# Streaming the experts' gate and up weights from DRAM and loading them into the array, in a routed macaron block

## The chip, the cores and the metric

One core of one Trainium2 chip. The metric is the device time of one execution in microseconds (us), as the median of the runs shown.

## What is computed

Three layers on 1024 rows (tokens) of 256 float32 values: a routed feed-forward layer, an attention-like layer (two mixes of a row with the row before it, with projections), and the same routed layer again with the same weights. This change is about the routed layer. Cut to what matters:

```python
def routed(flat):                                # 1024 x 256
    scores = sqrt(softplus(flat @ router_w.T))   # 1024 x 32
    idx = top_k(scores + expert_bias, 4)
    topv = scores[idx] / sum(scores[idx])
    probs = zeros(1024, 32); probs[token, idx] = topv
    out = 0
    for wg, wu, wd, p in experts:                # 32 of them, inner width 128
        g = clip(flat @ wg.T, -7, 7)
        u = clip(flat @ wu.T, -7, 7)
        out += p[:, None] * (silu(g) * u @ wd.T)
    return out + shared_expert(flat)             # the same form, without p
x = x + 0.5 * routed(layernorm(x))
x = x + attention(layernorm(x))
x = x + 0.5 * routed(layernorm(x))
```

The kernel computes each expert only for the tokens that chose it.

## The kernel before

A token with one of its four choices is a slot; there are 4096. The slots are sorted by expert and cut into 32 tiles of 128. A tile can hold slots of several experts, so the work is a list of 63 **pairs** of a tile and an expert: in each pair either the tile or the expert steps on by one, so the tile's number is the pair's number less its expert's. The list is made on the chip. It is packed into words of four 5-bit numbers (`e_tab` for experts, `t_tab` for tiles), and an engine that needs one loads a word into a register (`words_of`, for eight pairs at a time) and addresses memory with it. `mixture(f)` (f = 0, 1 for the two routed layers) exists once on each engine; order between engines is kept by semaphores written out by hand.

**Front of `mixture`.** From the chosen experts, one-hot arrays are made in fp16: `tile_1h` (line 1146, VectorE), `tile_n` = `tile_1h` times the token's number (line 1149, VectorE), `tile_k` (line 402, GpSimd) and `place_1h` in two halves (line 1152, VectorE). TensorE multiplies them (`invert`, line 533), which gives `x_row`, the token of each slot (line 1162). Then GpSimd's queue gathers the 32 tiles by indirect DMA from `n_dram` into a ring `xs` of four places (line 411).

**One pair j, before.** TensorE transposes the gathered tile (`turn_x`, line 557, for the first 32 pairs only); ScalarE copies it out into `xsT_all` (`keep_x`, line 835) and, once for every pair, copies the pair's tile again into `xsT` (`copy_x`, line 849). `gate_up` (line 577): two matmuls, each with one half of the tile's transposed rows as the loaded operand and 256 columns of gate and up weights as the moving one, out of `w_gu`, which holds all 33 experts on chip. VectorE clips (line 1214), ScalarE takes the silu (line 857), VectorE multiplies and masks with `owned`, the slots that belong to this expert (line 1220). TensorE transposes the result (`turn_hid`, line 586), ScalarE copies it (`copy_hid`, line 853), `down` (line 591) multiplies with `w_d`, and VectorE adds it to the tile's sum (`add_y`, line 1238). One iteration of `pairs` on TensorE issues, for pair j: `turn_hid(j)`, `turn_x` of tile j + 4, a wait for the clip of pair j + 1, `gate_up(j + 3)`, `down(j)`. 28 iterations have a `turn_x`, 32 have none; the last three downs alternate with the shared expert's (line 612). Once 32 pairs are through, GpSimd's queue scatters a finished tile per pair to `y_dram` (line 419).

**SyncE's queue** loads x, then the weights: eight experts ahead of the stored rows, the rest in groups, the last eight and the attention's weights (nine pieces) each behind a wait for `y_added`. After the scatters it loads the expert outputs of each token tile t (`load_outputs`, line 319), in the first layer into four places.

**Weighing** the four outputs of a token: a matmul per choice with a diagonal of probabilities (`weigh`, line 659; eight passes a tile) and an add on VectorE (line 1297); ScalarE makes the diagonals (line 978). In the second layer tile 1 goes to GpSimd and tile 3 to VectorE (`combine`, line 1284, four instructions a tile).

**Between the layers.** `shared_gate_up(1, 0)` (line 501) stands on TensorE ahead of `value(1, ...)` (line 718), whose sums end the attention; `warm` (line 471) are matmuls that only keep the array busy.

## Time and profile before

| | us |
|---|---|
| median of three runs | 432.22 (430.40 to 432.44) |
| the profiled execution, its own time | 430.71 |
| its span, first to last instruction | 429.0 |
| TensorE busy | 394.9 (92% of the span) |
| VectorE busy | 279.2 (65%) |
| ScalarE busy | 214.1 (50%) |
| GpSimd busy | 167.9 (39%) |
| granted TensorE clock, mean | 0.968 of full speed |

How to read it: PE is TensorE's matmuls, PEld its weight loads, which run beside them; DVE is VectorE, ACT ScalarE, POOL GpSimd, SP SyncE; a q behind a name is that engine's queue of instructions. In the program's text a float32 matmul is one instruction, in the trace two passes, each with its own load of 128 columns; a transpose is one pass. Matmuls are pipelined, so the time from start to start, not the duration of one, is what a pass costs. "arena" is the memory that most of the tiles named here share, "bank" is PSUM. The chain of waits is the work that ended last, followed back from the end of the program.

### The profile page before, as it was taken

To read this page: it belongs to the slowest core of one execution; us is meant where nothing else is said; L and a number is where in the kernel's file an instruction comes from. 1 tells how busy PE (TensorE), PEld (TensorE's weight loads), DVE (VectorE), ACT (ScalarE), POOL (GpSimd) and SP (SyncE) were. 2 spreads that over 40 slices of the span, in tenths; PEclk is the share of its full clock that TensorE was granted. 3 is DMA by queue.
4 is the path that set the end of the run, shared out by engine and by line. 5 is a ranking of instruction groups with operands and counts; after the bars stand their busy time and mean duration, and the time that the engine had idled before them with its cause. 6 is when DMAs were issued, how large, how long until landed. Compare 5 with 4: busy or idle time off the path is not lost.

```text
span 429.0 us, 8004 instructions
## 1 busy us (share of the span) xinstructions
PE 394.9 (92%) x2234; PEld 314.4 (73%) x2234; DVE 279.2 (65%) x780; ACT 214.1 (50%) x607; POOL 167.9 (39%) x184
## 2 busy tenths in 40 slices
PE   5996999999999797889999999966999999999977
PEld 5776788888888675355478657835888888888775
DVE  5478388888888625966335405588388888888613
ACT  1320577775556733556713433131377776556550
POOL 7005755522767506511202020102765630766720
PEclk9996799999999999999999999998699999999989
DMA  7975396550222282000000100010232320222275
GB/s 242 402 270 220 98 302 216 193 191 24 100 92 94 86 307 86 2 1 0 0 2 0 49 2 0 2 50 0 86 89 75 87 63 0 101 86 100 101 284 218
DMA packets 19434, 46.32 MB, mean 108 GB/s; under 512 B 3648, under 2 KB 7872, under 8 KB 19392
## 3 DMA queue, kind: packets, MB, share of 16 engines
q1 hardware_dynamic: 13248, 29.03, 18.9%
q0 software_dynamic: 6144, 16.79, 12.3%
q8 instruction: 20, 0.33, 0.3%
q14 instruction: 22, 0.18, 0.2%
HBM read 34.27 MB, written 11.53 MB: 107 GB/s over the span
## 4 chain that ended last, share of the span: by engine, by line
PE 79%; DVE 9%; DMA 7%; issue 2%; ACT 1%; POOL 1%; SPq 0%; DVEq 0%; ACTq 0%; POOLq 0%
PE bank L577 26%; PE bank L591 13%; PE bank L711 6%; PE bank L718 6%; PE bank L659 5%; PE bank L679 4%; PE bank L557 3%; PE bank L687 3%; PE bank L586 3%; DMA arena<-y_rows 3%; PE bank L501 2%; DMA arena<-n_rows,x_row 2%; DVE arena L1152 1%; PE bank L471 1%; PE bank L492 1%
## 5 line engine op out<-in xcount | busy, mean ns | idle before, releaser
L577 PE MATMUL bank<-w_gu,arena 128*128 x504 | 132.5, 386 | 0.1
L577 PEld LDWEIGHTS bank<-w_gu,arena 128*128 128x128 f32 x504 | 87.8, 195 | 12.2 <-ACT arena L849 0.6
L419 POOL DMA_INDIRECT y_rows<-arena,y_row x64 | 62.6, 978 | 54.1 <-DVE arena L1238 47.7
L411 POOL DMA_INDIRECT arena<-n_rows,x_row x64 | 62.6, 978 | 46.0 <-PE bank L557 32.8
L591 PE MATMUL bank<-w_d,arena 128*128 x252 | 75.5, 382 | 0.1
L1214 DVE TENSOR_SCALAR arena<-bank 128x256 f32<-128x256 f32 x126 | 53.4, 424 | 29.2 <-PE bank L577 28.7
L1238 DVE SCALAR_TENSOR_TENSOR arena<-arena,again,bank 128x256 f32 x126 | 60.6, 481 | 16.4 <-issue 7.7
L849 ACT COPY arena<-arena 128x256 f32 x126 | 51.0, 404 | 16.2 <-ACT arena L835 15.9
L853 ACT COPY arena<-bank 128x128 f32<-128x128 f32 x126 | 33.4, 265 | 51.1 <-PE bank L586 51.1
L591 PEld LDWEIGHTS bank<-w_d,arena 128*128 128x128 f32 x252 | 47.3, 190 | 8.1 <-issue 2.0
L1220 DVE SCALAR_TENSOR_TENSOR arena<-arena,owned 128x128 f32<-128x128 f32 x126 | 44.0, 349 | 3.1 <-ACT arena L857 0.7
L397 POOL TENSOR_TENSOR rstd<-var_eps,neg_half 128x4 f32<-128x4 f32 (+1 forms) x11 | 11.2, 1024 | 77.5 <-DVE var_eps L1048 56.1
L471 PE MATMUL bank<-upper,ones 128*128 128x128 bf16 x424 | 30.6, 241 | 8.8 <-DVE x_tok L1270 4.9
L857 ACT ACTIVATE arena<-arena 128x128 f32<-128x128 f32 x126 | 38.4, 305 | 0.0
L471 PEld LDWEIGHTS bank<-upper,ones 128*128 128x128 bf16 x424 | 29.0, 110 | 10.3 <-DVE x_tok L1270 5.7
L586 PE MATMUL bank<-ident,arena 128*128 128x128 f32 x126 | 34.4, 273 | 0.0
L718 PE MATMUL bank<-w_val,arena 128*128 128x256 f32 x128 | 28.1, 379 | 0.0
L711 PE MATMUL bank<-arena,w_key 128*128 128x512 f32 x64 | 27.8, 593 | 0.0
L718 PEld LDWEIGHTS bank<-w_val,arena 128*128 128x128 f32 x128 | 24.3, 190 | 3.6 <-issue 0.5
L557 PE MATMUL bank<-ident,arena 128*128 128x128 f32 x128 | 26.0, 287 | 0.9 <-DMA arena<-n_rows,x_row 0.9
L835 ACT COPY arena<-bank 128x256 f32<-128x256 f32 x64 | 23.8, 372 | 3.6 <-PE bank L557 3.6
L679 PE MATMUL bank<-arena,w_sq 128*128 128x512 f32 x48 | 21.2, 594 | 2.3 <-DVE arena L1319 2.3
(167 smaller groups left out, 484.0 us busy)
## 6 DMA issues: line engine op xcount, KB each, us to landing
w_gu<-in_wgu SPq DMA_DIRECT2D x16, 512.0 KB, 6.5
arena<-y_rows SPq DMA_DIRECT2D x16, 512.0 KB, 6.0
w_d<-in_wd SPq DMA_DIRECT2D x16, 256.0 KB, 7.1
n_rows<-n_tok SPq DMA_DIRECT2D x4, 512.0 KB, 5.9
w_sq<-in_wsq SPq DMA_DIRECT2D x5, 256.0 KB, 2.9
x_tok<-in_x SPq DMA_DIRECT2D x2, 512.0 KB, 4.1
arena<-n_rows,x_row POOLq DMA_INDIRECT x64, 2.8
w_key<-in_wkey SPq DMA_DIRECT2D x2, 512.0 KB, 3.8
```

The costliest lines, as they stand in the source:

```text
L411: nc.gpsimd.indirect_dma_start(out=xs[:, s % XRING, :], out_offset=None, in_=n_dram, in_offset=bass.IndirectOffsetOnAxis(ap=x_row[:, s:s + ...
L419: nc.gpsimd.indirect_dma_start(out=y_dram, out_offset=bass.IndirectOffsetOnAxis(ap=y_row[:, s:s + 1], axis=0), in_=y_all[:, s, :], in_offs ...
L471: pe.matmul(bank[b][:, 0:P], ones[:], upper[:], start=True, stop=True)
L577: mm = pe.matmul(bank[2 + u % 2][:, 0:2 * I], xsT[:, u % 2, k, :], w_gu[:, bass.ds(e, 1), k, :], start=(k == 0), stop=(k == KD - 1))
L586: pe.transpose(bank[4][:, 0:P], hid[:, u % 2, :], ident[:]).then_inc(hid_turned, 1)
L591: pe.matmul(bank[Y_BANKS[u % 4]][:, 0:D], hidT[:, u % 2, :], w_d[:, bass.ds(e, 1), :], start=True, stop=True) \
L711: mm = pe.matmul(bank[KEY_BANKS[n % 4]][:], w_key[:, k, b * P:(b + 1) * P], xc[:, 1, k, :], start=(k == 0), stop=(k == KD - 1))
L718: mm = pe.matmul(bank[b0 + t // 2][:, t % 2 * D:(t % 2 + 1) * D], kkT[:, c, t * P:(t + 1) * P], w_val[:, c, :], start=(c == 0), stop=(c == ...
L849: nc.scalar.copy(xsT[:, u:u + 1], xsT_all[:, bass.ds(t, 1)]).then_inc(xsT_copied, 1)
L1214: nc.vector.tensor_scalar(guc[:, u, :], bank[2 + u % 2][:, 0:2 * I], -ALPHA, ALPHA, ALU.max, ALU.min).then_inc(clipped, 1)
L1220: nc.vector.scalar_tensor_tensor(out=hid[:, u % 2, :], in0=sg[:, u % 2, :], scalar=owned[:, bass.ds(j, 1)], in1=guc[:, u, I:2 * I], op0=AL ...
L1238: nc.vector.scalar_tensor_tensor(out=y_t, in0=y_t, scalar=again[:, bass.ds(j, 1)], in1=bank[Y_BANKS[u]][:, 0:D], op0=ALU.mult, op1=ALU.add ...
```

## The change

- `w_gu` becomes a ring of eight places; SyncE loads the gate and up weights of each pair (256 KB) from DRAM, with the expert's number as a register in the DMA's address (`load_gate_up`), in both layers. Pairs 0 to 2 are loaded as soon as the list is there, 3 to 7 each behind a `turn_x`, later ones when `gate_up` of eight pairs before has freed the place. The weights lie in DRAM so that one expert's are contiguous. The shared expert has its own tile; all of `w_d` is loaded at the start. The attention's pieces are queued between the pairs' loads from pair 12 on.
- `gate_up` has the weights as loaded operand and the tile's rows (from `xsT_all`, at a register's address) as the moving one: four matmuls of 128 columns instead of two of 256. Its result is already transposed, so `turn_hid`, `copy_hid` and `copy_x` go. The product on VectorE loses its mask (a plain multiply); ScalarE masks the output of `down` instead (`mask_y`), and `add_y` adds that.
- `xs` gets eight places and its own memory.
- `tile_n` is made by ScalarE, in eight instructions, one a token tile.
- In the first layer VectorE combines tiles 2 and 6, in the second 3 and 6; the order of adds, statistics and mixes around them changes.
- `shared_gate_up(1, 0)` moves behind `value(1, ...)`: one half in the place of 30 `warm` matmuls, the other behind `logits(1, 2)`.

```diff
-XRING = 4
+XRING = 8
+WRING = 8
-GROUP, PIECE = 8, 2
+PIECE = 4
+ATTN_FROM = 12
-DVE_SUMS = ((), (3,))
-PE_SUMS = ((0, 1, 2, 3, 4, 5, 6, 7), (0, 2, 4, 5, 6, 7))
+DVE_SUMS = ((2, 6), (3, 6))
+PE_SUMS = ((0, 1, 3, 4, 5, 7), (0, 2, 4, 5, 7))
-        w_gu = sb("w_gu", [P, E + 1, KD, 2 * I])
+        sh_gu = sb("sh_gu", [P, KD, 2 * I])
+        w_gu = sb("w_gu", [P, WRING, KD, 2 * I])
...
+            def load_gate_up(f):
+                sp.wait_ge(pairs_ready, f + 1)
+                for j in range(NPAIR):
+                    if j % FIELDS == 0:
+                        word = nc.values_load_multi_w_load_instructions(
+                            e_tab[0:1, bass.ds(j // FIELDS, 1)], ...)[1][0]
+                    e = (word >> (FIELD * (j % FIELDS))) & ((1 << FIELD) - 1)
+                    if j >= WRING:
+                        sp.wait_ge(gu_done, f * NPAIR + j - WRING + 1)
+                    elif j >= LEAD:
+                        sp.wait_ge(xs_turned, f * ST + j - LEAD + 1)
+                    sp.dma_start(w_gu[:, j % WRING].rearrange("p k c -> p (k c)"),
+                                 wgu[bass.ds(e, 1)].rearrange("a p k c -> p (a k c)")).then_inc(gu_in[j % WRING], 16)
+                    n = (j - ATTN_FROM) // 2
+                    if f == 0 and (j - ATTN_FROM) % 2 == 0 and 0 <= n < ATTN_PIECES:
+                        sp.dma_start(*pieces[n]).then_inc(attn_in, 16)
...
                 def gate_up(j, u, e):
-                    due = pe.lower_val(j + (f * (NPAIR + 1) + 1))
-                    for k in range(KD):
-                        mm = pe.matmul(bank[2 + u % 2][:, 0:2 * I], xsT[:, u % 2, k, :], w_gu[:, bass.ds(e, 1), k, :],
-                                       start=(k == 0), stop=(k == KD - 1))
-                        if k == 0:
-                            mm.wait_op(xsT_copied, due, "sem-ge")
+                    due = pe.lower_val(min(j + 1, ST) + f * ST)
+                    r = j % WRING
+                    pe.wait_ge(gu_in[r], 16 * (f * len(range(r, NPAIR, WRING)) + j // WRING + 1))
+                    t = nc.s_assert_within(j - e, 0, ST - 1, ...)
+                    for g in range(2):
+                        for k in range(KD):
+                            mm = pe.matmul(bank[2 + u % 2][:, g * P:(g + 1) * P], w_gu[:, r, k, g * I:(g + 1) * I],
+                                           xsT_all[:, bass.ds(t, 1), k, :], start=(k == 0), stop=(k == KD - 1))
+                            if g == k == 0:
+                                mm.wait_op(xsT_kept, due, "sem-ge")
                     mm.then_inc(gu_done, 1)
-                def turn_hid(j, u):
-                    pe.wait_ge(hid_ready, j + (base + 1))
-                    pe.transpose(bank[4][:, 0:P], hid[:, u % 2, :], ident[:]).then_inc(hid_turned, 1)
...
+                act.wait_ge(tile_1h_ready, f + 1)
+                for t in range(NT):
+                    these = slice(t % HT * K, (t % HT + 1) * K)
+                    nc.scalar.activation(tile_n[:, :, t // HT, these], tile_1h[:, :, t // HT, these], ACT.Copy, scale=token_no[:, t:t + 1]).then_inc(tile_n_ready, 1)
...
+                def mask_y(j):
+                    if j >= 4:
+                        act.wait_ge(y_added, j + (base - 3))
+                    act.wait_ge(y_done, j + (base + 1))
+                    nc.scalar.activation(ym[:, j % 4, :], bank[Y_BANKS[j % 4]][:, 0:D], ACT.Copy, scale=owned[:, j:j + 1]).then_inc(y_masked, 1)
...
+                def pair(j, keep):
+                    if j > 0:
+                        mask_y(j - 1)
+                    silu(j + 2, (j + 2) % 4)
+                    if keep:
+                        keep_x(j + 4)
...
-                    nc.vector.scalar_tensor_tensor(out=hid[:, u % 2, :], in0=sg[:, u % 2, :], scalar=owned[:, bass.ds(j, 1)], in1=guc[:, u, I:2 * I],
-                                                   op0=ALU.mult, op1=ALU.mult).then_inc(hid_ready, 1)
+                    nc.vector.tensor_tensor(hidT[:, u % 4, :], sg[:, u % 2, :], guc[:, u, I:2 * I], ALU.mult).then_inc(hid_ready, 1)
...
-                    dve.wait_ge(y_done, j + (base + 1))
-                    nc.vector.scalar_tensor_tensor(out=y_t, in0=y_t, scalar=again[:, bass.ds(j, 1)], in1=bank[Y_BANKS[u]][:, 0:D],
+                    dve.wait_ge(y_masked, j - f + (base + 1))
+                    nc.vector.scalar_tensor_tensor(out=y_t, in0=y_t, scalar=again[:, j:j + 1], in1=ym[:, u, :],
                                                    op0=ALU.mult, op1=ALU.add).then_inc(y_added, 1)
...
-            for t in range(6):
+            for t in (0, 1, 3, 4, 5):
                 weigh(0, t)
             turn(0)
-            for t in (6, 7):
-                weigh(0, t)
+            weigh(0, 7)
...
-            shared_gate_up(1, 0)
             pe.wait_ge(sr_done, 4)
             value(1, range(4), 2)
             turn_tokens(1, 1)
             logits(1, 1)
-            warm(30)
+            shared_gate_up(1, 0, (0,))
             turn_tokens(1, 2)
             logits(1, 2)
+            shared_gate_up(1, 0, (1,))
             shared_gate_up(1, 1)
```

## Rows read from the trace of the kernel before

**Rows 1.** Page: the chain that ended last, shares of the span by line.

```profile
PE bank L577 26%; PE bank L591 13%; PE bank L711 6%; PE bank L718 6%; PE bank L659 5%; PE bank L679 4%; PE bank L557 3%; PE bank L687 3%; PE bank L586 3%; DMA arena<-y_rows 3%; PE bank L501 2%; DMA arena<-n_rows,x_row 2%; DVE arena L1152 1%; PE bank L471 1%; PE bank L492 1%
```

**Rows 2.** Chain of waits, first layer's pairs: start us, us, what.

```profile
50.44 1.12 PE bank L577 x4
...
96.11 0.87 PE bank L577 x4
...
141.55 0.87 PE bank L612 x4
```

**Rows 3.** Timeline, one pair without turn_x: start us, us, what [idle before <-releaser].

```profile
100.11 0.27 PE L586 MATMUL bank<-ident,arena 128*128 128x128 f32 x1
...
100.21 1.03 PE L577 MATMUL bank<-w_gu,arena 128*128 x4
...
101.08 0.59 PE L591 MATMUL bank<-w_d,arena 128*128 x2
...
101.28 0.42 DVE L1214 TENSOR_SCALAR arena<-bank 128x256 f32<-128x256 f32 x1 [0.17 <-PE bank L577]
```

**Rows 4.** Passes back to back, in the chain of waits; last, a load group by line.

```profile
12.37 3.49 PE bank L492 x32
...
228.72 0.87 PE bank L668 x8
229.59 6.91 PE bank L718 x32
...
L668 PEld LDWEIGHTS bank<-ident,arena 128*128 128x128 f32 x32 | 3.6, 141 | 3.5 <-DVE arena L1044 2.5 <-issue 0.8
```

**Rows 5.** Groups by line on DVE and ACT: busy us, mean ns | idle before.

```profile
L1238 DVE SCALAR_TENSOR_TENSOR arena<-arena,again,bank 128x256 f32 x126 | 60.6, 481 | 16.4 <-issue 7.7 <-PE bank L591 5.3
L1214 DVE TENSOR_SCALAR arena<-bank 128x256 f32<-128x256 f32 x126 | 53.4, 424 | 29.2 <-PE bank L577 28.7
...
L1220 DVE SCALAR_TENSOR_TENSOR arena<-arena,owned 128x128 f32<-128x128 f32 x126 | 44.0, 349 | 3.1 <-ACT arena L857 0.7
L857 ACT ACTIVATE arena<-arena 128x128 f32<-128x128 f32 x126 | 38.4, 305 | 0.0
...
L835 ACT COPY arena<-bank 128x256 f32<-128x256 f32 x64 | 23.8, 372 | 3.6 <-PE bank L557 3.6
...
L987 ACT ACTIVATE arena<-arena,prob 128x256 f32<-128x256 f32 x4 | 1.7, 496 | 2.1 <-DMA arena<-y_rows 2.1
```

**Rows 6.** Stretches (last two columns DMA share, GB/s); a DMA issue with time to landing.

```profile
58.00:64.00 6.00, 6.00 (x35) 5.27 (x35) 5.10 (x15) 4.42 (x16) 3.25 (x4) 1.00 0.93 322
...
104.00:120.00 16.00, 16.00 (x80) 13.24 (x79) 12.93 (x34) 9.24 (x34) 11.25 (x13) 1.00 0.27 92
...
w_sq<-in_wsq SPq DMA_DIRECT2D x5, 256.0 KB, 2.9
```

**Rows 7.** First layer's front: timeline; line 1152 (ns min/median/max); timeline; chain of waits.

```profile
31.95 2.62 POOL L402 TENSOR_TENSOR arena<-arena,choice_c 128x1024 f16<-128x1024 f16 x1 [22.16 <-DVE arena L1146]
...
L1152 DVE TENSOR_TENSOR arena<-w_key,split x4: 1214/2175/3137, 32.5 to 296.8; 128x2048 f16<-128x2048 f16 x4
...
40.23 0.15 DVE L1170 SCALAR_TENSOR_TENSOR t_tab<-bank,tile_word 1x16 int32<-1x16 f32 x1
...
45.35 1.71 PE bank L577 x4
```

**Rows 8.** Weighing in the first layer: a group by line; timeline.

```profile
L1284 DVE SCALAR_TENSOR_TENSOR x_tok<-arena,prob,x_tok 128x256 f32<-128x256 f32 x4 | 1.9, 482 | 0.1
...
173.07 10.54 PE L679 MATMUL bank<-arena,w_sq 128*128 128x512 f32 x24 [2.34 <-DVE arena L1319]
```

**Rows 9.** Between the layers: chain of waits.

```profile
258.23 3.52 PE bank L501 x8
...
275.65 0.70 DVE arena L1365
```

**Rows 10.** The end: chain of waits.

```profile
419.21 7.16 PE bank L659 x32
```

More of the change, by code:

```diff
@@ L238, in macaron_block @@
         shared_in, experts_in, attn_in = sem("shared_in"), sem("experts_in"), sem("attn_in")
+        gu_in = [sem(f"gu_in{r}") for r in range(WRING)]
         pool_const, iota_ready, pool_step = sem("pool_const"), sem("iota_ready"), sem("pool_step")
@@ L334, in _ @@
             assert len(pieces) == ATTN_PIECES
-            for n, (place, piece) in enumerate(pieces):
-                sp.wait_ge(y_added, GROUP + 2 * n + 1)
-                sp.dma_start(place, piece).then_inc(attn_in, 16)
+            load_gate_up(0)
             sp.wait_ge(scattered, 16 * ST)
@@ L857, in silu @@
                     nc.scalar.activation(sg[:, u % 2, :], guc[:, u, 0:I], ACT.Silu).then_inc(silu_done, 1)
-                def pairs(at, word, count, keep):
-                    t = words_of(word + 1, count // FIELDS)
-                    for v in range(count):
-                        copy_hid(at + v, v % 2)
-                        if keep:
-                            keep_x(at + (v + 4))
-                        copy_x(at + (f * ST + v + 5) if keep else ST * (f + 1), (v + 1 + LEAD) % 2, number(t, v))
-                        silu(at + (v + 2), (v + 2) % 4)
@@ L883, in mixture @@
+                act.wait_ge(sh_h_ready, 2 * (f + 1))
+                for s in range(4):
+                    keep_x(s, s % 2)
                 silu(0, 0)
-                keep_x(3, 1)
-                act.wait_ge(gu_done, base + 2)
-                copy_x(f * ST + 4, 1, number(t, 3))
                 silu(1, 1)
-                pairs(0, 0, PEELED, True)
-                for i in range(TURN_ROUNDS):
-                    pairs(i * UNROLL + PEELED, i * (UNROLL // FIELDS) + PEELED // FIELDS, UNROLL, True)
@@ L892, in mixture @@
-                for i in range(TURN_ROUNDS, ROUNDS):
-                    pairs(i * UNROLL + PEELED, i * (UNROLL // FIELDS) + PEELED // FIELDS, UNROLL, False)
-                for j in range(NPAIR - LEAD, NPAIR):
-                    copy_hid(j, j % 2)
-                    if j == NPAIR - LEAD:
-                        silu(NPAIR - 1, (NPAIR - 1) % 4)
+                for j in range(NPAIR - LEAD):
+                    pair(j, j < ST - 4)
+                mask_y(NPAIR - LEAD - 1)
+                silu(NPAIR - 1, (NPAIR - 1) % 4)
@@ L901, in mix_scale @@
+                for j in range(NPAIR - LEAD, NPAIR - 1):
+                    mask_y(j)
             def mix_scale(n, v, dst, half):
@@ L1435, in _ @@
             combine(1, (3,))
-            for t in (4, 5, 6, 7):
-                add_weighed(1, t)
+            add_weighed(1, 4)
+            combine(1, (6,))
+            add_weighed(1, 5)
+            add_weighed(1, 7)
 def kernel(**inputs):
```

141 lines of the change are left out of this document (63 added, 78 removed).

## The prediction

> **What bounds the kernel now.** I read the chain of waits by line first: TensorE's lines fill it, and the two routed layers' pairs lead: line 577 with 26%, line 591 with 13%, the transposes of lines 557 and 586 with 3% each [rows 1]. Then the chain in order of time. Start to start, 28 pairs with `turn_x` take 96.11 - 50.44 = 45.7 us, 1.63 each, and 32 without take 45.4 us, 1.42 each [rows 2]. The timeline of one pair shows why: transpose, gate and up, down follow each other without a hole, and the clip on VectorE waits for TensorE [rows 3]. What a pass costs I take from stretches of one kind only: 256 columns 6.91/32 = 216 ns; a transpose, with its own load of 128 columns and 128 columns moved, 0.87/8 = 109 ns; a pass that moves only 32 columns, and so shows the load, 3.49/32 = 109 ns [rows 4]. So a pair is 4 x 216 (gate and up) + 2 x 216 (down) + 109 (`turn_hid`) = 1.41 us, and two transposes more make 1.62. The pairs run at TensorE's pace of passes. The second layer repeats it.
>
> **Pairs, TensorE.** `gate_up` becomes 8 passes of 128 columns instead of 4 of 256. The trace has no matmul of this shape in float32; a transpose is nearest: the same load, the same columns. At 109 ns eight are 0.87 us, as four were (0.86). What goes is `turn_hid`, 109 ns in each of 63 pairs, twice: -13.7 us. Bounds for the pass: 109 from below (load and move both need it) and 141 from above, the length of one load as recorded for the transposes [rows 4], if a load could not start before the one ahead has ended. I take 109: the transposes, nearest in shape, run at it although their loads are recorded at 141.
>
> A rule that speaks against this: at 256 columns each pass of line 718 has its load, and still takes just what its columns take, so loads lie under the moves [rows 4]. The Trainium skill (TensorE: Matmul & The Clock Gate, Part 3, The mechanism) says that a load overlaps with matmuls in flight only where their row groups differ. By that rule, load and move would stand in line, 218 ns a pass, and the sum would be some 110 us worse; the trace disagrees with it.
>
> **Pairs, what lies beside.** TensorE's queue has five matmuls with a register in the address instead of three, and one more wait (`gu_in`). What it takes to issue them no row shows: from nothing to 0.1 us a pair, which is the whole gain (rival A). I take 1.5 us back for both loops together, mostly where it also loads words. VectorE: 424 (clip) + 481 (add) + at most 349 (the product loses its mask) = 1.25 us [rows 5], under the new 1.31; in the first 28 pairs probability steps come on top, but a pair there has 1.52. ScalarE: `copy_hid` and `copy_x` go, `mask_y` comes. A scaled read of 128x256 is seen at 496 ns out of SBUF, a copy out of PSUM at 372; I take 496. With silu 305 and `keep_x` 372 it is 1.17 us [rows 5] of 1.52, and 0.80 of 1.31 without `keep_x`. The new wait in ScalarE's queue, `mask_y(j-1)` for `down(j-1)`, has silu and `keep_x(j+4)` behind it, and `turn_x(j+5)` waits for that: some 0.2 + 0.50 + 0.31 + 0.37 = 1.37 of 1.52 us. Covered, barely; without the cover 0.1 us x 28 x 2 = 5.6 us. `add_y` now waits for ScalarE, with the next clip behind it; that clip is needed only two `gate_up`s on, so a late one costs nothing.
>
> **Pairs, weights.** Each pair wants 256 KB. With a gather of 128 KB per 1.52 us that is 259 GB/s, with a scatter per 1.31 us 300 GB/s. A stretch with gathers and loads moved 322 GB/s at a share of 0.93, and scatters alone take 0.27 [rows 6]. So it fits with little to spare. Eight places give seven pairs' lead, 9 to 11 us, against 2.9 us for landing 256 KB beside gathers [rows 6]. In the first layer nine pieces (3.4 MB) over some 16 pairs (24 us) raise the demand to 399 GB/s: 9.7 MB at 322 is 30 us, 6 us behind at the end, which the lead less the landing (7.7 us) covers. `xs` with eight places costs and brings nothing: pairs ran at the sum of passes, so gathers were not late. SyncE's own work, a wait, a word each four pairs and one issue a pair, goes in parallel; the queue's next issue is a pair later, and what stands behind the loads (the outputs of the layer) waits for the last scatter anyway. Ahead of the stored rows this queue now puts 4 MB of `w_d` where 3 MB of both kinds stood; the rows are wanted only by the gathers, so I cost that at nothing (1 MB is some 3 us if they were late).
>
> **Fronts.** VectorE loses `tile_n`, and `place_1h`'s first half starts that much earlier. Its two halves take 3.14 and 1.21 us, the long one beside GpSimd's 2.62 [rows 7]; I read that as VectorE held while GpSimd works. If GpSimd wins again the end moves little, if VectorE goes first by up to 2.6; ScalarE's eight parts lie beside it, and the shared expert's silu behind them waits for VectorE in any case. I take 0.6 each. But the first weights can only be asked for after the list (40.4 us [rows 7]): landing 2.9, issue and word about one more, so 44.3 at best, against a first `gate_up` at 45.35 [rows 7]. That leaves 0.6 less up to 0.7 of waiting: -0.5 for both, bounds -5 (both gain 2.6) and +4 (a first landing beside the gathers takes twice as long).
>
> **Weighing, first layer.** TensorE weighs six tiles instead of eight: 2 x 8 x 216 = 3.5 us less ahead of the projections at 173.07, which wait for VectorE's mix [rows 8]. VectorE combines two at 4 x 482 = 1.93 each [rows 8] while TensorE weighs others; tile 6's load in SyncE's queue now waits for the combine of tile 2, and tile 7's behind it. Bounds 0 (their loads late) and -4 (the statistics of half the tiles are through earlier); I take -3.2.
>
> **Between the layers.** The shared expert's first half, 3.52 us, leaves the path ahead of `value`, whose end releases VectorE at 275.65 [rows 9]: -3.5. One part replaces `warm`, of the same length; the other lies under VectorE's choice of experts; if that cover fell short, 1.8 us would come back.
>
> **The end.** Four tiles' weighing in a row end it, 7.16 us [rows 10]; with tile 6 on VectorE, three: -1.8. Whether tile 7's load has landed by then no row shows, so -0.8 to -1.8; I take -1.5.
>
> **Sum.** -13.7 + 1.5 - 0.5 - 3.2 - 3.5 - 1.5 = -20.9, against the profiled execution's own 430.7 (span 429.0 and 1.7 around it): 409.8. The median shown is 432.2, 1.5 above that execution; I forecast 410.5 for the median after, between the two offsets.
>
> **Rivals.**
> A, the pairs keep their pace: TensorE's queue, more register work per pair, or ScalarE's chain takes the place of the removed transpose. For it: the period shrinks and the issuing grows. Against it: with `turn_x` the queue already issues three instructions more per pair without a hole. 430.7 - 8.7 = 422.
> B, slower: TensorE becomes bound by its loads. At 141 ns a pass, gate and up grow by 8 x 32 ns in 126 pairs, +32 us: 442. It decides from 20.9/(126 x 8) = 21 ns more, a pass of 130 ns. Against it: transposes at 109, and line 492's passes, which carry ordinary float32 loads. The rule cited above, at 218 ns, ends near 520; the trace gives it next to nothing (0.01, within B's chance).
> C, slower: the stream starves the pairs. A layer moves 24.9 MB in its pairs; (63 x 256 KB, 64 x 128 KB); at 322 GB/s that is 77 us, under the 91.1 - 60 x 0.109 + 0.75 = 85.3 forecast for the stretch of [rows 2]. The gain is gone at 85.3 + 20.9/2 = 95.7 us, so it decides from 260 GB/s; at 240 a layer's pairs take 104 us: 447.
> D, the front gains its 2.6 us in both layers and weighing its 4: 405.
> That the larger rings do nothing by themselves is part of the forecast.
>
> **Chances and range.** Forecast 0.65; A 0.14; D 0.06; pairs somewhat slower so that all cancels, within 2.2 us of now, 0.03; B 0.08; C 0.04. Half a per cent, 2.2 us, is about what a measurement tells from none. Faster: 0.65 + 0.14 + 0.06 = 0.85; same 0.03; slower 0.12. The range 404 to 424 takes in D, the bounds of the front and of weighing, and A.
>
> **What would show it.** Right: passes of line 577 at 109 ns start to start; pairs at 1.31 and 1.52 us without holes; clips still waiting for TensorE; weights landing in 3 to 6 us with TensorE never waiting for them but at the first pair; `value` some 3.5 us earlier against the key matmuls; three weighings at the end. Wrong: waits of line 577 for a DMA or for ScalarE, holes ahead of its loads, passes over 120 ns, or a granted clock under full speed inside the pairs, where it is 1.00 now [rows 6].

## The result and the profile after

424.61 us median (four runs, 424.14 to 425.78) against 432.19: ratio 0.9838, interval [0.9803, 0.9872]. The forecast was 410.5, its range 404 to 424: the kernel is faster, but by 7.6 us instead of 21.7. The profiled execution took 425.07 (span 423.3), where the working of the forecast had 409.8.

Costliest groups by line in the changed kernel (busy us, mean ns | idle time ahead of them and what ended most of it):

```profile
L590 PE MATMUL bank<-arena,w_gu 128*128 (+1 forms) x1008 | 137.7, 280 | 0.3
L590 PEld LDWEIGHTS bank<-arena,w_gu 128*128 128x128 f32 x1008 | 128.2, 194 | 10.1 <-issue 5.5
```

No DMA is named as the releaser of these loads; that the weights are there when the passes want them is settled by the run without the stream, below. New are 10.1 us in which loads of line 590 come late, 5.5 of them "issue". The chain of waits of the changed kernel in order of time (start us, us, what), with the lines that answer to [rows 2, 8, 9, 10]:

```profile
15.78 8.65 PE bank L509 x16
...
41.71 4.87 DMA xs<-n_rows,x_row
46.62 0.69 PE bank L566 x2
47.31 1.71 PE bank L590 x8
...
52.16 1.13 PE bank L590 x8
53.94 0.89 PE bank L590 x8
55.49 1.04 PE bank L590 x8
...
98.54 0.89 PE bank L590 x8
99.86 0.89 PE bank L590 x8
...
141.39 0.86 PE bank L624 x4
...
169.78 12.25 PE bank L688 x24
...
270.63 0.70 DVE arena L1355
...
400.37 0.97 POOL y_rows L427
401.65 2.41 DMA y_rows<-arena,y_row
404.93 6.75 DMA arena<-y_rows
411.81 8.94 PE bank L668 x32
```

Eight passes of `gate_up` take 0.89 us, 111 ns each (109 forecast). From 52.16 the 28 pairs with `turn_x` take (98.54 - 52.16)/28 = 1.656 us each, more than the 1.63 of [rows 2], and their starts stand 1.55 and some 1.75 apart in turn; the 32 behind them take (141.39 - 98.54)/32 = 1.339 against 1.42. The projections start at 169.78 against 173.07 [rows 8], and VectorE's line 1355, released by the value products, at 270.63 against 275.65 [rows 9]. The gather at 41.71 is the second one of the layer; its landing holds the transposes of 46.62 and the first `gate_up` behind them. At the end GpSimd's scatters (L427) stand in the chain, and the 32 passes that weigh (L668) take 8.94 us, not the 7.16 of [rows 10], as TensorE has half of its clock in the first of them. A stretch of 1.8 us there (the third number from the end is the granted clock):

```profile
413.60:415.40 1.80, 1.80 (x5) 1.39 (x5) 0.13 (x1) 0.00 (x0) 1.45 (x2) 0.50 1.02 414
```

Cut at the same events, both spans add up as follows (us; the first gather is GpSimd's first indirect DMA, the pairs begin with the first down projection):

(The forecast's -0.5 for the fronts is 0.6 less ahead of each layer's first gather and 0.7 of waiting behind it.)

| stretch | before | after | forecast of the difference | measured |
|---|---|---|---|---|
| to the first gather | 39.28 | 40.18 | -0.6 | +0.90 |
| to the first down projection, layers 1 / 2 | 12.11 / 11.24 | 12.94 / 11.62 | +0.7 together | +1.21 |
| to the last `turn_x` | 42.93 / 42.84 | 43.71 / 44.33 | -12.2 with the next | +2.27 |
| to the first shared down projection | 47.07 / 47.08 | 44.40 / 44.43 | | -5.32 |
| to the first projection | 31.68 | 28.55 | -3.2 | -3.13 |
| to the first value product | 48.58 | 50.28 | 0 | +1.70 |
| to the second layer's first gather | 78.76 | 74.61 | -4.1 | -4.15 |
| from the second layer's shared down projection to the end | 27.38 | 28.28 | -1.5 | +0.90 |
| sum | 429.0 | 423.3 | -20.9 | -5.6 |

The largest part of the 15.3 us between forecast and result lies in the pairs with `turn_x`; some more at the end, in the routing and in front of the value products. The timeline of two such pairs (start us, us, engine, line [idle before <-releaser]):

```profile
69.70 0.60 PE L600 MATMUL bank<-w_d,arena 128*128 x2
...
69.92 0.36 PEld L566 LDWEIGHTS bank<-ident,xs 128*128 128x128 f32 x2
...
70.25 0.97 PEld L590 LDWEIGHTS bank<-arena,w_gu 128*128 128x128 f32 x8
...
70.40 0.47 ACT L854 ACTIVATE arena<-bank,owned 128x256 f32<-128x256 f32 x1 [0.82 <-PE bank L600]
...
70.77 0.30 ACT L858 ACTIVATE arena<-arena 128x128 f32<-128x128 f32 x1
...
70.97 0.36 ACT L847 COPY arena<-bank 128x256 f32<-128x256 f32 x1
...
71.47 0.36 PEld L566 LDWEIGHTS bank<-ident,xs 128*128 128x128 f32 x2
...
72.00 0.97 PEld L590 LDWEIGHTS bank<-arena,w_gu 128*128 128x128 f32 x8 [0.18 <-issue]
...
72.52 0.36 ACT L847 COPY arena<-bank 128x256 f32<-128x256 f32 x1
...
73.29 0.36 PEld L566 LDWEIGHTS bank<-ident,xs 128*128 128x128 f32 x2
```

Behind the down projection (L600) ScalarE works `mask_y` (L854), silu (L858), `keep_x` (L847) one behind the other, as the forecast laid them out; `keep_x` ends at 71.33, and the next transposes (L566), which need its bank, load 0.14 us later. The load of `gate_up` behind them stands 0.53 us after theirs, against 0.33 in the pair before: the hole of 0.18 "issue". The longer pair lets `keep_x` (72.88) finish 0.41 ahead of the next transposes, so the pair after it has no hole, and so on in turn.

### The profile page after: what moved, and what is told of

Its sections match the earlier page's. It is cut to its first block, busy times and chain, and to the rows that moved or that the text cites. A ratio compares the mean times of both kernels' runs of the same rounds, so it can differ in the third digit from the quotient of the medians.

```text
span 423.3 us, 9126 instructions
## 1 busy us (share of the span) xinstructions
PE 388.4 (92%) x2558; PEld 318.1 (75%) x2558; DVE 262.1 (62%) x789; ACT 188.3 (44%) x481; POOL 172.3 (41%) x184
## 4 chain that ended last, share of the span: by engine, by line
PE 75%; DVE 11%; DMA 5%; POOL 4%; issue 3%; ACT 1%; DVEq 0%; SPq 0%; POOLq 0%; ACTq 0%
PE bank L590 26%; PE bank L600 12%; PE bank L720 6%; PE bank L727 6%; PE bank L688 5%; PE bank L479 4%; PE bank L566 3%; PE bank L696 3%; PE bank L668 3%; DMA xs<-n_rows,x_row 2%; POOL y_rows L427 2%; PE bank L509 2%; DVE arena L1133 2%; DMA arena<-y_rows 2%; PE bank L500 1%
## 5 line engine op out<-in xcount | busy, mean ns | idle before, releaser
L590 PE MATMUL bank<-arena,w_gu 128*128 (+1 forms) x1008 | 137.7, 280 | 0.3
L590 PEld LDWEIGHTS bank<-arena,w_gu 128*128 128x128 f32 x1008 | 128.2, 194 | 10.1 <-issue 5.5
L854 ACT ACTIVATE arena<-bank,owned 128x256 f32<-128x256 f32 x124 | 58.7, 473 | 86.2 <-PE bank L600 46.2
L1224 DVE SCALAR_TENSOR_TENSOR arena<-arena,again 128x256 f32 x124 | 60.1, 485 | 51.3 <-ACT arena L854 50.7
L427 POOL DMA_INDIRECT y_rows<-arena,y_row x64 | 64.3, 1005 | 62.7 <-DVE arena L1224 53.5
L419 POOL DMA_INDIRECT xs<-n_rows,x_row x64 | 63.8, 997 | 31.9 <-PE bank L566 13.0
L600 PE MATMUL bank<-w_d,arena 128*128 x252 | 75.9, 383 | 0.1
L600 PEld LDWEIGHTS bank<-w_d,arena 128*128 128x128 f32 x252 | 38.7, 192 | 0.9 <-issue 0.4
L858 ACT ACTIVATE arena<-arena 128x128 f32<-128x128 f32 x126 | 37.6, 300 | 1.6 <-DVE arena L1195 1.5
L1201 DVE TENSOR_TENSOR arena<-arena 128x128 f32<-128x128 f32 x126 | 35.5, 282 | 1.0 <-ACT arena L858 1.0
L847 ACT COPY arena<-bank 128x256 f32<-128x256 f32 x64 | 23.2, 363 | 17.4 <-PE bank L566 17.4
L566 PE MATMUL bank<-ident,xs 128*128 128x128 f32 x128 | 25.6, 283 | 3.5 <-DMA xs<-n_rows,x_row 3.5
L566 PEld LDWEIGHTS bank<-ident,xs 128*128 128x128 f32 x128 | 17.9, 146 | 10.1 <-DMA xs<-n_rows,x_row 4.3
L720 PEld LDWEIGHTS bank<-arena,w_key 128*128 128x128 f32 x64 | 12.2, 190 | 14.4 <-issue 14.3
```

Source lines behind the costliest of these rows:

```text
L419: nc.gpsimd.indirect_dma_start(out=xs[:, s % XRING, :], out_offset=None, in_=n_dram, in_offset=bass.IndirectOffsetOnAxis(ap=x_row[:, s:s + ...
L427: nc.gpsimd.indirect_dma_start(out=y_dram, out_offset=bass.IndirectOffsetOnAxis(ap=y_row[:, s:s + 1], axis=0), in_=y_all[:, s, :], in_offs ...
L566: mm = pe.transpose(bank[b][:, k * P:(k + 1) * P], xs[:, r, k * P:(k + 1) * P], ident[:])
L590: mm = pe.matmul(bank[2 + u % 2][:, g * P:(g + 1) * P], w_gu[:, r, k, g * I:(g + 1) * I], xsT_all[:, bass.ds(t, 1), k, :], start=(k == 0), ...
L600: pe.matmul(bank[Y_BANKS[u % 4]][:, 0:D], hidT[:, u % 4, :], w_d[:, bass.ds(e, 1), :], start=True, stop=True) \
L720: mm = pe.matmul(bank[KEY_BANKS[n % 4]][:], w_key[:, k, b * P:(b + 1) * P], xc[:, 1, k, :], start=(k == 0), stop=(k == KD - 1))
```

## The experiments

Theories for what is missing: 1, `turn_x` waits for `keep_x`, and the register work of `gate_up` behind that wait then comes late; 2, VectorE's probability steps, which lie in these pairs; 3, the register work alone; 4, the stream delays the gathers that open a layer's pairs; 5, GpSimd's queue of scatters bounds the end; 6, TensorE at half of its clock. Ratios are to the kernel before, on the same chip.

**Two banks for the transposes** (0.9726 [0.9679, 0.9773], 422.23 us).

```diff
-turn_x((at + v + 4) % XRING, nth(at + v + 4), at + (f * ST + v + 4))
+turn_x((at + v + 4) % XRING, nth(at + v + 4), at + (f * ST + v + (3 if at else 4)), (0, 4)[v % 2])
-keep_x(j + 4)
+keep_x(j + 4, (0, 4)[j % 2])
```

> The transposes of a gathered tile go to banks 0 and 4 in turn instead of to bank 0 alone, so turn_x waits for keep_x of the tile before the last and no longer of the last. Theory 1 (turn_x waits for ScalarE's keep_x, TensorE's sequencer stands at that wait, and the register work of gate_up behind it then shows as the hole of 0.18 us in every other pair): the hole goes, the 28 pairs with turn_x fall from 1.656 to about 1.55 us, both layers together give 5.9 us, 418.7 us, ratio to before 0.969. Theory 2 (VectorE's probability steps make the alternation) and theory 3 (the register work of TensorE's sequencer, whatever waits ahead of it): no change, 424.6 us, 0.984.

To the last `turn_x` 40.78 and 40.86 us, instead of 43.71 and 44.33: 6.4 us, what theory 1 named (5.9). The median gained less, about 4.9 us (0.9838 to 0.9726), and in this profile the beginnings of both layers, up to the first down projection, are longer than in the changed kernel's: 14.39 and 13.84 us instead of 12.94 and 11.62.

**`keep_x` first** (0.9704 [0.9652, 0.9757], 420.96 us; again on another chip 0.9711 [0.9667, 0.9756], 420.2).

```diff
 def pair(j, keep):
+    if keep:
+        keep_x(j + 4)
     if j > 0:
         mask_y(j - 1)
     silu(j + 2, (j + 2) % 4)
-    if keep:
-        keep_x(j + 4)
```

> Only ScalarE's order in a pair is changed: keep_x(j+4), then mask_y(j-1), then silu(j+2), instead of mask_y, silu, keep_x. Theory 1: keep_x ends 0.7 us earlier after its transposes, the hole goes, but silu comes 0.36 us later and with it the down projection; 28 pairs at about 1.55 us, 418.7 us, 0.969; if silu's delay reaches TensorE the pairs stay near 1.66 or get longer, 424 to 428 us. Theories 2 and 3: no gain, 424.6 us or later, 0.984 or more.

40.78 and 41.11 us. Two pairs of that kernel's timeline:

```profile
70.45 0.36 PEld L566 LDWEIGHTS bank<-ident,xs 128*128 128x128 f32 x2
...
70.78 0.97 PEld L590 LDWEIGHTS bank<-arena,w_gu 128*128 128x128 f32 x8
...
71.08 0.37 ACT L847 COPY arena<-bank 128x256 f32<-128x256 f32 x1 [0.48 <-PE bank L566]
...
72.02 0.36 PEld L566 LDWEIGHTS bank<-ident,xs 128*128 128x128 f32 x2
...
72.34 0.97 PEld L590 LDWEIGHTS bank<-arena,w_gu 128*128 128x128 f32 x8
...
73.56 0.36 PEld L566 LDWEIGHTS bank<-ident,xs 128*128 128x128 f32 x2
```

`keep_x` ends 0.57 us ahead of the transposes that need its bank, and every pair is 1.55 us long (70.45, 72.02, 73.56), the loads of lines 566, 590 and 600 one behind the other. The second run of this kernel (expected as below) is the measure for two later ones.

> keep_x first on ScalarE once more, as the measure for the next two on this chip: ratio to before 0.970; from the first shared down projection of the second layer to the end 28.1 to 29.1 us.

**Probability steps later** (0.9878 [0.9833, 0.9923], 429.32 us).

```diff
-PROB_AT = (1, 3, 5, 7, 9, 11, 13, 15, 17, 19, 21, 23, 24, 25, 26, 27)
+PROB_AT = tuple(range(29, 60, 2))
```

> The sixteen probability steps of VectorE stand behind pairs 29, 31, ... 59, which turn no tile, instead of behind pairs 1 to 27. Theory 2: the 28 pairs with turn_x lose their alternation and fall to about 1.55 us in both layers (5.9 us, 418.7 us, 0.969), unless the later pairs take up what the steps cost (0.42 us of VectorE in each). Theories 1 and 3: the pairs with turn_x keep 1.656 us, 424.6 us, 0.984.

To the last `turn_x` 43.93 and 44.11 us, unchanged; behind it 46.13 and 45.60 instead of 44.4. Theory 2 falls, and these profiles have the steps cheaper where they were.

**A fixed place for the moving operand** (0.9573 [0.9531, 0.9615], 416.74 us), **and with `keep_x` first** (0.9603 [0.957, 0.9637], 415.8 us).

```diff
-t = nc.s_assert_within(j - e, 0, ST - 1, ...)
-xsT_all[:, bass.ds(t, 1), k, :]
+sh_hT[:, k * P:(k + 1) * P]
```

> The moving operand of gate_up's four passes is read from one fixed place (128 columns of the shared expert's hidden tile), so the choice of the pair's tile is left out of the computation, and with it the subtraction and the address registers on TensorE's queue. Theory 3: the hole ahead of gate_up's loads goes, and pairs with turn_x fall to 1.55 us, those without from 1.339 to about 1.30 us; 5.9 + 2.5 = 8 us, 416 us, 0.964. Theories 1 and 2: at most a few hundredths of a us per pair with turn_x, 422 to 424.6 us, 0.978 to 0.984.

> keep_x first and gate_up's moving operand at one fixed place, so the choice of the pair's tile is left out. If the wait for keep_x and the register work behind it are two halves of one hole (theory 1), taking both away gives no more in the pairs than either: 40.8 us between the first down projection and the last turn_x, 0.957 to 0.965 as with the fixed place alone. If they are separate costs (theory 3 beside theory 1), the pairs with turn_x fall by another 2 to 3 us a layer: 0.945 to 0.95.

To the last `turn_x` 40.62 and 41.53 us with the fixed place alone, 40.63 and 41.26 with both: no more than either gives. So the hole has two halves, and taking away the wait or the register work behind it closes it. The rest of these two kernels' gain lies elsewhere: some 0.5 us in each layer's pairs without `turn_x`, and in the beginnings, 12.21 and 12.27 us in the first layer and 11.08 and 11.28 in the second, where the clock was up (below).

The Trainium skill (Perfetto Trace Analysis, Sequencer-only Instruction (DRAIN, etc)) describes an instruction of the sequencer's own: it waits for its semaphores in the sequencer, and the next one is fetched and decoded only after it. The hole of 0.18 us behind the wait, which goes with the wait or with the register work, agrees with it; that the wait ahead of `turn_x` is such an instruction, no run here shows.

**No stream** (0.9806 [0.9762, 0.9851], 423.72 us).

```diff
+if f == 0 and j < WRING:
     sp.dma_start(w_gu[:, j % WRING]...)
...
-pe.wait_ge(gu_in[r], 16 * (f * len(range(r, NPAIR, WRING)) + j // WRING + 1))
+pe.wait_ge(gu_in[r], 16)
```

> Only the first eight loads of gate and up weights are left in, in the first layer; every later pair computes with weights of one of those eight pairs, so the weights are wrong experts' from the ninth pair on, and the waits for a place are as they were. Theory 4 (the stream's loads stand beside the gathers at the start of a layer's pairs and delay them): in the second layer the time from the first gather's issue (294.67) to gate_up(0) (301.65) falls from 7.0 to about 5.5 us, and the gathers' landing from a median of 5.1 to about 3 us; the first layer, whose first loads are left in, changes by less; 1.5 to 2.5 us in all, 422.5 us, ratio 0.979. If the stream also sets the pace of the pairs (weights late), pairs without turn_x fall under 1.33 us too: below 420 us, 0.973. If the gathers' landing is long for another reason: 424.6 us, 0.984.

The pairs keep their pace (43.90 + 44.21 and 44.28 + 44.13 us, against 43.71 + 44.40 and 44.33 + 44.43): the stream does not bound them. The second layer's beginning shrinks to 10.42 us, 5.45 of them up to `gate_up(0)` (11.62 and 6.98 with the stream; both profiles have the full clock from `gate_up(0)` on). A row of the DMA issues at that beginning (KB each, median us to landing) with the stream, then without:

```profile
xs<-n_rows,x_row POOLq DMA_INDIRECT x9, 4.1
```

```profile
xs<-n_rows,x_row POOLq DMA_INDIRECT x9, 2.8
```

2.8 us is about what the kernel before shows there (2.7). Theory 4 holds, at some 1.5 us in that layer; in the other profiles with the stream that show it, this median is 3.2 to 5.1 us.

**First loads paced** (`keep_x` first; 0.9681 [0.9645, 0.9717], 418.49 us).

```diff
-elif j >= LEAD:
-    sp.wait_ge(xs_turned, f * ST + j - LEAD + 1)
+elif j >= 1:
+    sp.wait_ge(xs_turned, f * ST + max(j - LEAD + 1, 1))
```

> keep_x first on ScalarE as in the earlier run, and only the first load of weights is issued at once; the next three wait until the first gathered tile is turned. Theory 4 (loads of weights beside the gathers delay them): the second gather lands as in the kernel before, and the time from the first gather to the first down projection, 12.8 to 14.4 us with the loads issued at once, falls to about 11.5 in each layer; 2 to 3 us under the run with keep_x first alone: ratio 0.965. Rival: the second and third pair now wait for their weights instead (issue at the turn of the first tile, landing 3 us later, wanted 2 us later), the sum of both stays: 0.970.

`gate_up(0)` comes 5.92 and 6.44 us after the first gather (7.94 and 6.91 unpaced), but the first down projection 14.43 and 12.57 (14.43 and 12.03): what the gathers gain, the next pairs' weights lose. The chain of waits there shows the second `gate_up` (49.93) behind its weights:

```profile
45.63 3.73 DMA w_gu<-in_wgu
...
49.93 2.07 PE bank L590 x8
```

The rival is right.

**Half of the scatters** (second layer; on the changed kernel 0.9894 [0.9841, 0.9946], 428.0 us; with `keep_x` first 0.9685 [0.964, 0.9731], 417.92 us).

```diff
-for s in range(ST):
+for s in range(f, ST, 1 + f):
     pool.wait_ge(y_added, f * NPAIR + s + E)
-sp.wait_ge(scattered, 2 * 16 * ST)
+sp.wait_ge(scattered, 16 * ST + 8 * ST)
```

> In the second layer only every other tile of outputs is scattered, so half of the rows that are weighed there are those of the first layer. Theory 5 (GpSimd's scatters, 1.28 us of its queue each, are the bound at the end of the second layer's pairs): the last scatter starts within 0.4 us of the last addition instead of 1.26 after it, and the end comes about 1 us earlier: 423.6 us, 0.981; up to 2 us if the scatters' writes also slow the last pairs. If the last outputs' landing or the loads of the outputs set the end whatever the queue does: 424.6 us, 0.984.

> keep_x first, and in the second layer only every other tile of outputs is scattered, so half of the rows weighed there are those of the first layer. Theory 5 (the queue of scatters is the bound at the end): last scatter 0.3 us behind the last addition, the stretch from the first shared down projection to the end about 27.5 us, and the time 0.8 to 1.2 us under the run with all scatters, ratio lower by 0.002 to 0.003. Rival (the loads of the outputs that follow take it back): the last scatter is earlier, the end is not, same ratio within 0.001. Rival (leaving scatters out lengthens the beginnings of the second layer's pairs, as the earlier run seemed to show): ratio higher by 0.004.

The last addition (L1220) and the last scatters (L427) of the changed kernel, then of the second of these runs:

```profile
399.91 0.48 DVE L1220 SCALAR_TENSOR_TENSOR arena<-bank,owned,arena 128x256 f32 x1
400.37 0.97 POOL L427 DMA_INDIRECT y_rows<-arena,y_row  x1 [0.31 <-issue]
401.65 0.97 POOL L427 DMA_INDIRECT y_rows<-arena,y_row  x1 [0.30 <-issue]
```

```profile
393.03 0.48 DVE L1220 SCALAR_TENSOR_TENSOR arena<-bank,owned,arena 128x256 f32 x1
393.79 0.97 POOL L427 DMA_INDIRECT y_rows<-arena,y_row  x1 [1.58 <-DVE arena L1220]
```

A scatter holds GpSimd's queue for 1.28 us, and the last one starts 1.26 us behind the end of the last addition, with nothing but the queue ahead of it; with half of them 0.28. From the shared down projection to the end the two runs take 27.79 and 26.82 us; the fifteen profiles with all scatters and the new weighing, 27.7 to 29.1. So the queue costs about 1 us up to the last scatter; that it reaches the end, one of the two runs shows, as the first lies inside the range of the fifteen. Behind the scatters stand the loads of the outputs: the second run's chain goes from this load straight into the last eight passes that weigh:

```profile
399.47 10.46 DMA arena<-y_rows
```

The first run's median did not fall: its profile has the longest beginning of all (14.79 us in the second layer), so it alone decided nothing. The second run's ratio lies 0.0026 under that of the kernel beside it, inside both intervals, and does not show it.

**The shared expert's products back** (0.9937 [0.9903, 0.997], 429.42 us).

```diff
 logits(1, 0)
+shared_gate_up(1, 0)
 ...
-shared_gate_up(1, 0, (0,))
+warm(30)
 ...
-shared_gate_up(1, 0, (1,))
```

> The shared expert's gate and up products of the second layer go back to where the kernel before has them: the first half whole behind the logits of the first four tiles, with the 30 warming matmuls behind the logits of the next two. The forecast's step (3.5 us off the path between the layers) right: 428 us, 0.992, and the value products start about 3.4 us later against the end of the key products. Wrong (the gain seen there comes from elsewhere, or the products delay the routing in their new place by as much): 424.6 us, 0.984.

From the first value product to the second layer's first gather 298.11 - 218.70 = 79.41 us, against 74.6 in the changed kernel: 4.8, more than the step's 3.5. Up to VectorE's line 1355 it is 54.00 us, as in the kernel before, against 50.57 in the changed one: 3.4, the step. Of the rest, 1.3 us lie in the routing's matmuls (lines 520 to 530; 3.20 us, 1.87 in the changed kernel), which in this profile run at a granted clock of 0.50 and there at 1.00.

**The weighing back** (0.9926 [0.9885, 0.9968], 430.37 us).

```diff
-DVE_SUMS = ((2, 6), (3, 6))
-PE_SUMS = ((0, 1, 3, 4, 5, 7), (0, 2, 4, 5, 7))
+DVE_SUMS = ((), (3,))
+PE_SUMS = ((0, 1, 2, 3, 4, 5, 6, 7), (0, 2, 4, 5, 6, 7))
...
```

> The weighing goes back to the kernel before: TensorE weighs all eight tiles of the first layer and six of the second, and VectorE's combine of tiles 2 and 6, and of 6, is gone; its steps and mixes stand in the order of before. By the forecast (3.2 us at the first layer's weighing, 1.5 at the end): 429.3 us, 0.995. By the trace of the changed kernel (the projections start 3.3 us earlier but run at half of the clock for longer and end 1.6 earlier; the end gives 0.4 because the loads of the outputs set it): 426.6 us, 0.9885.

From the shared down projection to the projections 32.08 us (28.4 to 29.7 in the others); from that of the second layer to the end 28.87, inside what the others take. So the first layer's step is worth its 3.2 us, and the one at the end next to nothing.

**The changed kernel once more** (0.9857 [0.9814, 0.99], 425.95 us).

> The changed kernel itself, unaltered, beside the next three on one chip: ratio to before 0.984 as in the first comparison, if chips do not differ in it; the pairs with turn_x at about 44 us a layer between the first down projection and the last turn_x, as in every run so far that keeps the order of ScalarE.

The pairs with `turn_x` repeat (43.76 and 44.41). But the first gather comes at 38.67, the projections to the value products take 48.58, and the second beginning 13.91: the same program, and three stretches differ by 1.5 to 2.3 us. In each it is the clock. The shared expert's 16 products in the first layer (L509) take 8.65 us in the chain above, and 7.11 in the timeline of this run; the first 24 projections 12.25 and 10.54 (granted clock 0.50 and 1.00 in their first 3 us); the second layer's `gate_up(0)` 1.06 and 1.91. At the end this run has the full clock in the passes where the first had 0.50, and takes 27.71 us, still 0.3 more than the kernel before.

**Warming matmuls ahead of the projections** (`keep_x` first; 0.9683 [0.9652, 0.9715], 419.14 us).

```diff
+warm(40, 4)
 for m in range(3):
     project(m, 0)
```

> keep_x first, and 40 warming matmuls (2.3 us at the full clock) in TensorE's wait of 2.76 us between the last weighed tile and the projections of the first layer, into bank 4. Theory 6 (the idle engine loses the clock, 0.63 in the first 3 us of the projections, 1.7 us): projections at the full clock in every run, their start to the value products' 48.6 us instead of 50.2; 1.7 us under keep_x first alone: 0.9665. Rival (the lower clock there comes from elsewhere: a run with the same code up to there kept 1.00): 0.970, and with a warming run at half the clock, 2 us later: 0.975.

TensorE's timeline there, where the changed kernel has a wait of 2.76 us:

```profile
164.08 1.96 PE L668 MATMUL bank<-arena 128*128 128x256 f32 x8 [0.21 <-DMA arena<-y_rows]
165.88 2.40 PE L479 MATMUL bank<-upper,ones 128*128 128x128 bf16 x40
168.79 10.54 PE L688 MATMUL bank<-arena,w_sq 128*128 128x512 f32 x24 [0.51 <-DVE x_tok L1284]
```

48.58 us to the value products here and in the two other runs with this filling (48.58 and 48.59), against 50.1 to 51.5 in eleven of the fourteen profiles without it that keep the new weighing, and 48.6 in three. The profiles speak for theory 6; the medians (0.9683 beside 0.9704 and 0.9711) can't tell it. How long the unfilled wait is does not tell the two kinds apart: 2.02 and 2.48 us left the full clock, 2.03 and 2.10 half of it.

**Two banks on top, with that filling** (0.9697 [0.9653, 0.9741], 418.59 us).

> keep_x first, the transposes in banks 0 and 4 in turn, and 40 warming matmuls ahead of the projections of the first layer; all of the computation is there. If the wait for keep_x is gone with either edit alone (theory 1): the pairs stay at 40.8 us between the first down projection and the last turn_x, and the ratio is that of keep_x first with the filling, 0.967 to 0.968. If some of the wait is left: the pairs fall by up to 0.03 us each, 0.8 us a layer, and the ratio to 0.964.

40.99 and 41.08 us to the last `turn_x`: either edit takes the whole wait.

**Warming matmuls in the wait for the second gather** (`keep_x` first; 0.9629 [0.958, 0.9678], 417.33 us), **and with the filling ahead of the projections** (0.9595 [0.9545, 0.9645], 416.0 us).

```diff
 turn_x(0, nth(0), f * ST)
+warm(28)
 turn_x(1, nth(1), f * ST, 1)
```

> keep_x first, and 28 warming matmuls between the transposes of the first and of the second gathered tile of each layer, in TensorE's wait for the second gather. If the idle time there keeps the clock at half: gate_up(0) and gate_up(1) take 0.9 to 1.1 us each instead of up to 1.92, the first gather to the first down projection falls from some 14 and 13 us to about 12.5 and 11.5, 2 to 3 us in all, ratio 0.964 to 0.966. If only the gathers' landing counts, or the clock stays low whatever runs there: the warming matmuls cost nothing or up to 1 us a layer (2.4 us at half of the clock for a wait of 1.9), ratio 0.970 to 0.975.

> keep_x first with both fillings, the 28 warming matmuls at the beginning of each layer's pairs and the 40 ahead of the projections of the first layer; all of the computation is there. If both work, 0.964 less 0.002 to 0.003: 0.962. If only the one ahead of the projections does: 0.968.

TensorE at the second layer's beginning with `keep_x` first alone, then with the 28 matmuls:

```profile
295.90 0.64 PE L566 MATMUL bank<-ident,xs 128*128 128x128 f32 x2
298.41 0.69 PE L566 MATMUL bank<-ident,xs 128*128 128x128 f32 x2 [1.88 <-DMA xs<-n_rows,x_row]
298.89 1.92 PE L590 MATMUL bank<-arena,w_gu 128*128 128x128 f32 x8
300.60 0.63 PE L566 MATMUL bank<-ident,xs 128*128 128x128 f32 x2
301.02 1.92 PE L590 MATMUL bank<-arena,w_gu 128*128 x8
```

```profile
294.25 0.64 PE L566 MATMUL bank<-ident,xs 128*128 128x128 f32 x2
294.67 1.84 PE L479 MATMUL bank<-upper,ones 128*128 128x128 bf16 x28
296.62 0.44 PE L566 MATMUL bank<-ident,xs 128*128 128x128 f32 x2
296.89 1.06 PE L590 MATMUL bank<-arena,w_gu 128*128 128x128 f32 x8
297.78 0.38 PE L566 MATMUL bank<-ident,xs 128*128 128x128 f32 x2
298.00 1.06 PE L590 MATMUL bank<-arena,w_gu 128*128 x8
```

Above, two transposes take 0.64 us and eight passes 1.92, as at 1.2 GHz. Below, the first two transposes also take 0.64, and the granted clock rises from 0.50 to 1.00 during the filling: behind it two transposes take 0.38 to 0.44 and eight passes 1.06, as at 2.4 GHz, though the second gather is waited for in both. The beginnings take 12.21 and 11.69 us (with both fillings 12.17 and 11.80), against 13.2 to 14.4 and 12.0 to 14.2 in the five profiles with `keep_x` first, `gate_up` as it is and no change to the beginnings. The part from `gate_up(0)` on, in which the gathers' landing counts least, takes 4.6 to 4.8 us in all four, and 5.5 to 8.5 in the first layer of every unfilled profile of the changed kernel and its variants. In the second layer the full clock also came without a filling: the first profile of `keep_x` first has it (12.03). Some is given back: the second layer's pairs take 42.09 and 41.89 us to the last `turn_x`, 41.0 to 41.1 in those five; why, no run here shows. The interval of the first median overlaps those of `keep_x` first alone, that with both fillings lies under them. The last kernel leaves nothing out and is the fastest here of which that is true, 416.0 us: under both kernels of the case.

The Trainium skill (TensorE: Matmul & The Clock Gate, Part 1: The HAM clock gate) says that a gate sets the array's clock by how busy TensorE has lately been. The two fences agree with it: eight passes take 1.92 us behind a wait of 1.88, and 1.06 behind the 28 matmuls.

## Why the forecast was wrong

**Passes: right.** 111 ns for a pass with its own load, between the bounds of 109 and 141. Rival B (130 ns and more) is out, and so is the rule weighed against the change: 218 ns would have made eight passes 1.74 us, and they take 0.89.

**Pairs without `turn_x`: right but for a little.** 1.339 instead of 1.31 us; over 64 pairs that is 1.9 us, about the 1.5 set aside for issuing.

**Pairs with `turn_x`: the step that failed.** "Covered, barely; without the cover 0.1 us x 28 x 2 = 5.6 us." The chain `mask_y`, silu, `keep_x`, `turn_x` was found, put at 1.37 of 1.52 us, and taken as covered. It was not: 1.656 us a pair came, and moving `keep_x` or giving it a second bank brought 6 us back in the pairs. The term that was too small is the 0.2 for what lies around ScalarE's work. In the two pairs above, `mask_y` starts (70.40) 0.48 us behind the loads of the transposes (69.92), as it waits for the down projection ahead of them (69.70 and 0.60 long); ScalarE's three take 0.93 (to 71.33), less than the 1.18 forecast; the next transposes load 0.14 later (71.47). That is 1.55 us from one pair's transposes to the next, the whole of the pair and not 90% of it. So TensorE's sequencer comes to stand at the wait, and the register work that had run ahead then costs a hole of its own, 0.18 us in every other pair. This is rival A in half of the pairs; its 422 lies nearer the result than the forecast, and both of its causes, ScalarE's chain and TensorE's issuing, were needed.

**Weights: right.** The stream never starves the pairs (rival C): without it they have the same pace.

**Fronts: the term was mis-sized.** -0.5 was the sum. The routing did lose 0.6 (38.67 against 39.28 with the clock up). But the forecast priced a slow landing of the weights, as a bound, and not one of the gathers, which in the second layer went from 2.8 to 4.1 us. In most profiles TensorE stays at half of its clock behind that wait for one to three `gate_up`s; the kernel before has it for two in the first layer and one in the second. In the profile of the result the two beginnings cost 1.21 us more than before; over the other profiles of unfilled kernels with the whole stream and the tile's rows as the moving operand, the second beginning costs 0.8 to 3.6 more.

**Weighing, first layer: right in place, in part given back later.** The projections start 3.13 us earlier (3.2 forecast), and in eleven of fourteen profiles some 1.7 of it goes to half of the clock in them. That the new weighing is the cause is not shown: three profiles with it keep the clock, as do the two with the old one.

**Between the layers: right.** -4.15 against -4.1: 3.43 up to VectorE's line 1355 (3.5 forecast) and 0.72 in the routing behind it (0.6). Undone, the step costs the 3.4 again.

**The end: wrong in sign.** -1.5 forecast, +0.90 seen. The forecast asked whether a load would have landed, and named no bound for it. The queue of scatters adds 1 us ahead of the last scatter. Behind it the seventeen profiles with the new weighing are of two kinds. In seven, the result's among them, the last 32 passes run in part at half of the clock (8.94 us instead of 7.16). In ten, the repeated run's among them, the chain goes from a load of the outputs into the last 8 or 24 passes, as behind 399.47 above. Either way weighing one tile less on TensorE wins next to nothing.

The range missed by 0.6 us: it took in the ends of the front and of rival A, but no sum of A with a lost end.

Left open: why the second layer's beginning had the full clock in some profiles (both with the fixed place, the first of the changed kernel and of `keep_x` first, and the one without the stream) and half of it in the others; and how much of any one median is the clock's part, as the runs of one kernel scatter by 1.5 to 8 us. No run tests the larger ring `xs`, which the forecast put at nothing.

## What to carry to other kernels

A chain on another engine that is reckoned at 90% of the new period is not cover: count it from one use on the critical engine to the next, with what lies between the engines, and put the instruction that the critical engine waits for first in its queue, or give it a second buffer, before counting the gain. In this kernel a wait that ended just in time still cost 0.18 us, as the work that the sequencer would have done ahead came behind it. When a stage gets shorter, look at the engines that were just under its pace (here GpSimd, 1.28 us a scatter beside pairs of 1.34) and at the granted clock behind each gap in TensorE: two fillings of dummy matmuls took the ratio from 0.971 to 0.960, measured on two chips.

## What was not expected of the hardware

Executions of one program differ in whether TensorE has the full clock in particular stretches, by 1.5 to 2.3 us in each of three (the shared expert's products, the projections, the second layer's beginning), though the program is the same; the end is a fourth, as in seven of seventeen profiles of the new weighing. A filling of 1.8 to 2.9 us in the gap ahead of two of these had the clock up behind it in every profile taken with it (three and two kernels). Loads of 256 KB beside indirect gathers of 128 KB lengthen the gathers' landing from 2.8 to 4.1 us at a layer's beginning, while later, in the middle of the pairs, the stream costs the pairs nothing that shows.
